# A graph-attention kernel: the waits of the edge stage's gathers, and how far they run ahead

### What does this kernel compute?

```python
h = (xn @ W).reshape(N, HEADS, HEAD_DIM)
a_src = jnp.einsum('nhd,hd->nh', h, att_src)
a_dst = jnp.einsum('nhd,hd->nh', h, att_dst)
e = jax.nn.leaky_relu(a_src[src] + a_dst[dst], NEG_SLOPE)
emax = jax.ops.segment_max(e, dst, num_segments=N)
ee = jnp.exp(e - emax[dst])
denom = jax.ops.segment_sum(ee, dst, num_segments=N)
msg = h[src] * (ee / denom[dst])[:, :, None]
agg = jax.ops.segment_sum(msg, dst, num_segments=N)
```

### What was edited?

The gathers of group g used to wait, for g of 4 or more, on half and on all of the sum steps of group g-4, and on three marks of group g-2 (scores turned, candidates turned, maxima made). Now, for g of 2 or more, the first part (four tiles) waits for the maxima of group g-2, and for g of 3 or more the second, third and fourth part wait for two, five and eight sum steps of group g-3. Groups 1 and 2 also wait at their second and third part for the scores and the candidates of the group before. The four buffers stay.

```diff
-        assert NT < NG
+        assert NT < NG and NGB >= 4
...
                 for t in range(GT):
-                    if g >= NGB and t % QUART == 0:
-                        if t == QUART:
-                            pool.wait_ge(asrc_turned, g - 1)
-                        if t == 2 * QUART:
-                            pool.wait_ge(cand_turned, g - 1)
-                        if t == 3 * QUART:
-                            pool.wait_ge(maxima_made, g - 1)
-                        pool.wait_ge(summed, GS * (g - NGB) + (GS // 2 if t < 2 * QUART else GS))
+                    if g >= 2 and t == 0:
+                        pool.wait_ge(maxima_made, g - 1)
+                    if g >= 3 and t and t % QUART == 0:
+                        pool.wait_ge(summed, GS * (g - 3) + (2, 5, GS)[t // QUART - 1])
+                    if g in (1, 2) and t == QUART:
+                        pool.wait_ge(asrc_turned, g)
+                    if g in (1, 2) and t == 2 * QUART:
+                        pool.wait_ge(cand_turned, g)
                     k = g * GS + t // 2
                     pool.indirect_dma_start(
                         gath[g % NGB][:, t, :], None, node_table,
```

### What does the profiler show before the change?

How to read it: one execution, slowest core, us unless ns; L and a number is a source line. 1 busy time by engine, 2 the same in 40 slices (tenths; PEclk the granted TensorE clock), 3 DMA queues, 4 the chain that set the end, 5 groups by cost and what they waited for, 6 DMA issues and landing times.

```text
span 2364.8 us, 42760 instructions
## 1 busy us (share of the span) xinstructions
PE 1773.4 (75%) x12098; PEld 1547.4 (65%) x12098; DVE 1801.2 (76%) x5476; ACT 1348.7 (57%) x3115; POOL 1194.4 (51%) x1167
## 2 busy tenths in 40 slices
PE   6526655666556665566655799999299999999998
PEld 5424444444444444444434689898299999999998
DVE  7369999999999999999999788887445555555544
ACT  3345554555444554445543587877266666666665
POOL 3377777777777777777770124444222222222223
PEclk9857777777777777777777899999699999999999
DMA  7766777677776767767673222322735346535432
GB/s 235 192 197 198 205 211 208 197 205 201 203 203 197 202 196 204 201 192 205 196 199 129 59 82 96 105 83 73 220 71 118 46 86 159 113 51 145 91 47 37
DMA packets 276605, 358.06 MB, mean 151 GB/s; under 512 B 118917, under 2 KB 208862, under 8 KB 271634
## 3 DMA queue, kind: packets, MB, share of 16 engines
q1 hardware_dynamic: 211954, 202.64, 28.0%
q0 software_dynamic: 63840, 151.61, 27.4%
q10 hardware_dynamic: 576, 1.09, 0.2%
HBM read 460.74 MB, written 95.79 MB: 235 GB/s over the span
## 4 chain that ended last, share of the span: by engine, by line
PE 46%; DVE 33%; issue 11%; POOL 3%; DVEq 2%; ACT 2%; DMA 2%; SPq 0%; ACTq 0%; POOLq 0%
PE bank L1141 12%; PE bank L1143 12%; PE bank L1142 12%; PE bank L942 6%; DVE edge_mem L1010 4%; DVE win_mem L1036 3%; POOL edge_mem L761 3%; DVE edge_sum L1055 2%; DVE win_mem L1032 2%; DVE win_mem L974 2%; DVE piece_lo L1137 2%; DVE edge_mem L1069 2%; PE bank L827 1%; DVEq L971 1%; DVE old L971 1%
## 5 line engine op out<-in xcount | busy, mean ns | idle before, releaser
L761 POOL DMA_INDIRECT edge_mem<-node_table,src_col x880 | 850.9, 967 | 305.1 <-issue 249.6
L942 PE MATMUL bank<-edge_mem 128*128 128x264 f32 x1760 | 522.8, 456 | 17.7 <-issue 9.2
L1141 PE MATMUL bank<-expert_rounded 128*128 128x256 f32 x1792 | 509.6, 284 | 34.5 <-DVE expert_rounded L1137 29.9
L1142 PE MATMUL bank<-expert_rounded 128*128 128x256 f32 x1792 | 509.1, 284 | 0.0
L1143 PE MATMUL bank<-expert_rounded 128*128 128x256 f32 x1792 | 509.0, 284 | 0.0
L942 PEld LDWEIGHTS bank<-edge_mem 128*128 128x128 f32 x1760 | 380.3, 225 | 129.2 <-issue 48.9
L1863 POOL DMA_INDIRECT out<-expert_mem,slot_tok x112 | 174.3, 1556 | 507.6 <-DVE expert_mem L1800 490.5
L1141 PEld LDWEIGHTS bank<-expert_rounded 128*128 128x128 f32 x1792 | 346.1, 193 | 34.9 <-issue 34.9
L1137 DVE TENSOR_TENSOR expert_rounded<-expert_mem,expert_rounded 128x512 fp32r<-128x512 f32 x280 | 194.0, 693 | 217.9 <-ACT expert_rounded L1850 144.8
L1142 PEld LDWEIGHTS bank<-expert_rounded 128*128 128x128 f32 x1792 | 346.2, 193 | 0.0
L1143 PEld LDWEIGHTS bank<-expert_rounded 128*128 128x128 f32 x1792 | 346.1, 193 | 0.0
(11 more groups left out here) (234 smaller groups left out, 3605.2 us busy)
## 6 DMA issues: line engine op xcount, KB each, us to landing
expert_rounded<-split_w SPq DMA_DIRECT2D x224, 1024.0 KB
edge_mem<-step_place SPq DMA_DIRECT2D x55, 512.0 KB, 6.6
split_w<-piece_hi SPq DMA_DIRECT2D x72, 256.0 KB
split_w<-piece_lo SPq DMA_DIRECT2D x72, 256.0 KB
piece_full<-in_L_ffn_W SPq DMA_DIRECT2D x64, 256.0 KB
expert_mem<-expert_rows SPq DMA_DIRECT2D x224, 64.0 KB, 2.8
edge_mem<-node_table,src_col POOLq DMA_INDIRECT x880
node_table<-win_mem SPq DMA_DIRECT2D x12, 544.0 KB, 4.4
```

Of the source, the lines that this page charges most:

```text
L761: pool.indirect_dma_start(gath[g % NGB][:, t, :], None, node_table, bass.IndirectOffsetOnAxis(ap=src_col[:, k, t % 2:t % 2 + 1], axis=0)). ...
L942: ins = pe.matmul(bank[4 + at % 3][:, 0:AGG], onehot[g % 2][:, 2 * k + j, :], gath[g % NGB][:, 2 * k + j, 0:AGG], start=(j == 0), stop=(j ...
L1141: pe.matmul(out_ap, s_hi, m_lo, start=start, stop=False)
L1142: pe.matmul(out_ap, s_lo, m_hi, start=False, stop=False)
```

### How long did it take before?

| what | value |
|---|---|
| median of 3 runs | 2365.31 us |
| the profiled execution, its own time | 2366.03 us |
| its span | 2364.8 us |
| VectorE (DVE) busy | 1801.2 us, 76% |
| TensorE (PE) busy | 1773.4 us, 75% |
| ScalarE (ACT) busy | 1348.7 us, 57% |
| GpSimd (POOL) busy | 1194.4 us, 51% |

### Faster or slower?

The kernel needs nearly the same time, 0.29% more.

The changed kernel takes 2372.36 us (median of 24 runs, 2368.62 to 2377.05), the kernel before 2365.53 us (2358.83 to 2369.93). The ratio is 1.0029, 95% interval 1.0022 to 1.0035: 6.8 us slower, a small difference that the interval keeps clear of zero. The profiled execution took 2372.83 us, its span is 2371.6 us against 2364.8.

The account below looks back on a forecast made before the run. The prediction took VectorE's round in the edge stage to set the period. To 2365.3 us it added 0 us for steady rounds, 1 us for the last group and 1 us for late landings: 2367 us, range 2359 to 2379.

Parts of the forecast that it names:

- within 0.2%: Whole kernel: the forecast case that its time stays within 0.2% of the kernel before, chance 0.63.
- the sum: Whole kernel: 0 us for the steady edge-stage rounds plus 2 us, added to 2365.3 us, giving 2367 us.
- the 2 us that it does have: Edge stage: 1 us for the last group's gathers overlapping one more round, 1 us for scattered late landings.
- VectorE sets the pace, GpSimd has nearly 1 us to spare a round: Edge stage: VectorE busy nine tenths or more; a group's gathers cost GpSimd 20.0 us against rounds of about 21.
- The idle time moves to the maxima, the sum-step waits pass free: Edge-stage rounds: GpSimd's nearly 1 us idle moves to the maxima at a round's end; the other three waits cost nothing.
- ScalarE's slack swallows the lost lead: Edge-stage rounds: one group of lead less only shrinks ScalarE's slack, later 8.93 us to spare each round.
- a steady sum of 0 us: Steady edge-stage rounds: the change was to add 0 us.
- the argument from the early rounds of the old trace: Early edge-stage rounds: at 184.72 ScalarE had waited 6.71 us for the gather, yet exponentials still came 20.9 us apart.
- The forecast of where a group lands: Edge stage: all issued about 20.2 us after the maxima, landing 3 to 5 us later, 2 to 4 into the round.
- 1 us for the last group: End of the edge stage: the last group's gathers overlap one more round, 1 us added.
- 1 us for late landings: Edge stage: scattered late landings of gathers, 1 us added.
- The strongest way to the other side: Edge stage: landings drift to 6 us, ScalarE's weight pieces reach VectorE late, 0.3 us in 50 rounds, 15 us, 2380 us.

### Why was the prediction right or wrong?

The main cause first: the change gave the gathers of groups 1 and 2 waits that they did not have, at the start of the edge stage, where GpSimd has no gathers in stock. They stopped GpSimd for 1.1, 3.9 and 1.6 us, while in the kernel before it ran through this stretch without a stop. VectorE, which sets the pace, then idled 8.1, 1.3 and 1.0 us in the first three rounds behind ScalarE's late score copies, where it had idled 4.3 us in the first alone: 6.2 us more, of a measured loss of 6.8. With those waits alone taken out, the kernel took 0.9998 of the time before (0.9989 to 1.0007); with those waits alone put into the old kernel, it took 1.0035 of it (1.0021 to 1.0049).

- **The range and the likeliest case.** Forecast were 2367 us and a range of 2359 to 2379; 2372.36 us lies inside. But "within 0.2%" had the most weight, 0.63, and 0.29% slower came, which had 0.25. That the range holds is partly luck: the 6.8 us come from waits that the sum has no term for, and the 2 us that it does have were put down to other things.
- **VectorE sets the pace, GpSimd has nearly 1 us to spare a round.** Right. The sixteen gathers of a group take 20.0 us against rounds of about 21.
- **The idle time moves to the maxima, the sum-step waits pass free.** Right for the steady rounds. GpSimd waited 55.6 us in 48 rounds at the maxima and 7.0 us in 23 waits at the sum steps, never over 0.3 us there, which is the ordinary gap.
- **ScalarE's slack swallows the lost lead: a steady sum of 0 us.** Right, and the argument from the early rounds of the old trace, which already ran with late score copies, held. Copies waited for their gather in 54 rounds, 240.6 us in all, and from the ninth round to the last the changed kernel was 0.6 us quicker, not slower. The forecast of where a group lands was right as well (3 to 5 us after its issue, 2 to 4 us into the round): in a round near 1055 us a group's last gather record ended at 1052.46 us and its scores were copied at 1056.40, 3.9 us later and 3.1 us after the maxima. The kernel with two groups of lead and without the waits of groups 1 and 2 took 2365.65 us beside 2366.67.
- **The step that failed: the sum had no term for the start.** The prediction followed a round of the steady state, said that the waits should pass free, and added 1 us for the last group and 1 us for late landings. It never priced the four lines for groups 1 and 2; they are not mentioned. The old trace had the numbers. GpSimd finished issuing group 0 at 118.7 us, its scores were copied only at 124.23, and its candidates were turned just before 134.18. With 5.0 us for a part of four gathers, group 1 would ask for the turned scores at about 123.7 us; let go after the copy, at about 125, it would ask for the turned candidates near 130, and get them at 134. That makes two stops and puts group 1's end some 5 us later. Measured were 1.1 and 3.9 us.
- **The 1 us for the end and the 1 us for late landings.** Neither shows. The last two rounds took 19.75 and 19.73 us against 19.77 and 19.73, and without the waits of groups 1 and 2 the new rule took 0.9998 of the time before.
- **The strongest way to the other side.** The mechanism was named rightly (weight pieces behind the copy on ScalarE reach VectorE late), but it was put into 50 rounds at 0.3 us, 2380 us. It acted in three, with 3.9, 1.3 and 1.0 us more than before, and by the start waits, not by the shorter lead.

A small loss at the start stays to the end. In the old kernel with the new start waits, no score copy waited any more from 332 us on, and the stage still took 5.3 us longer from its first gather to its last exponentials: GpSimd catching up does not make VectorE's rounds shorter.

### What carries over to other kernels?

A wait that costs nothing in a steady round must be priced again for the first rounds, where no stock has been built up: write down when the first groups ask and when the mark they ask for is set, and count landing time, not only issue time. What the pacing engine idled there was not made good later, while lead in the steady state could be given up for nothing, since the late consumer had slack of its own: here one group of lead was worth nothing that the runs could show, and four start-up lines cost all of the loss. When a change holds a rule for the steady state and special cases for the first items, cross the two in experiments: each alone says which one acts.

### What did the runs show of the hardware?

A gather's record on GpSimd ends well before its data are there. In the changed kernel the record of group 0's sixteenth gather ended at 118.50 + 0.95 = 119.45 us and the copy that waited for the group's data began at 124.55, 5.1 us later; in the kernel before the same distance was 5.6 us. The Trainium skill says in "Perfetto Trace Analysis", section "DMA Instruction — SWDGE (GPSIMD)", that the recorded end of such an instruction is the end of descriptor generation and not of data movement; the trace agrees in that the data were not there when the record ended. The distance is as long as group 1's two stops together (1.13 + 3.86 = 5.0 us): had the copy begun at 119.45, both stops would be about gone, by an estimate from these rows that leaves all else as it is.

The distance is not a constant. Group 1's last gather was issued 5.6 us later than before (143.53 against 137.91 us), but its scores were copied only 4.2 us later (146.35 against 142.19). The distance from the end of its record to the copy fell from 3.3 to 1.8 us. What changed it was not tested.
